# Node update and finish of a two-layer graph network: one chain of groups, or two chains half a group apart

**Trace summary.** How to read it: one execution, slowest core, us unless ns; L and a number is a source line. 1 busy time by engine, 2 the same in 40 slices (tenths; PEclk the granted TensorE clock), 3 DMA queues, 4 the chain that set the end, 5 groups by cost and what they waited for, 6 DMA issues and landing times. The chain is left out here.

```text
span 5347.9 us, 202779 instructions
## 1 busy us (share of the span) xinstructions
PE 4480.1 (84%) x82850; PEld 4399.7 (82%) x82850; DVE 3467.8 (65%) x5450; ACT 2722.6 (51%) x4613; POOL 1960.0 (37%) x1750
## 2 busy tenths in 40 slices
PE   3089999999999999999999999999444999999544
PEld 3089999999999999999999999999443999989433
DVE  4677676767676767676767676754233888888343
ACT  0166565656565656565656565665101777777100
POOL 0565555555555555555555555550000000000000
PEclk9899999999999999999999999999555999999555
DMA  9477777777777777777777777763101000000010
GB/s 386 162 268 238 228 236 226 234 227 238 227 234 233 235 229 239 228 235 230 237 229 235 233 234 232 236 214 114 26 24 27 9 9 9 9 10 9 20 31 22
DMA packets 466835, 895.82 MB, mean 168 GB/s; under 512 B 111431, under 2 KB 344129, under 8 KB 463601
## 3 DMA queue, kind: packets, MB, share of 16 engines
q1 hardware_dynamic: 372065, 602.89, 36.8%
q0 software_dynamic: 92752, 250.20, 13.8%
q10 hardware_dynamic: 1152, 29.90, 1.3%
HBM read 576.81 MB, written 306.04 MB: 165 GB/s over the span
## 5 line engine op out<-in xcount | busy, mean ns | idle before, releaser
L618 POOL DMA_INDIRECT dealt_dram<-dense,idx x1612 | 1846.3, 1145 | 1561.1 <-issue 1322.1
L674 ACT ACTIVATE tcopy<-bank 128x512 bf16<-128x512 bf16 x2600 | 1541.9, 598 | 1303.5 <-PE bank L798 1287.3
L752 PE MATMUL bank<-xin,oh 128*128 128x194 bf16 x7800 | 1145.5, 255 | 13.5 <-issue 9.9
L777 PE MATMUL bank<-xin,oh 128*128 128x194 bf16 x7644 | 1105.8, 253 | 0.0
L726 PE MATMUL bank<-wa_parts,tcopy 128*128 128x64 bf16 x15600 | 890.8, 194 | 5.4 <-issue 5.1
L795 PE MATMUL bank<-ident_b,oh 128*128 128x128 bf16 x5200 | 753.4, 227 | 169.1 <-ACT tcopy L674 73.6
L917 DVE TENSOR_TENSOR oh<-keys,iota_slot 128x1280 bf16<-128x1280 bf16 x520 | 498.5, 959 | 555.1 <-PE bank L755 549.8
L1576 ACT ACTIVATE n_adj<-bank 128x512 bf16<-128x512 f32 x1040 | 593.8, 597 | 262.3 <-PE bank L1592 262.0
L777 PEld LDWEIGHTS bank<-xin,oh 128*128 128x128 bf16 x7644 | 680.5, 118 | 1.0
L723 PE MATMUL bank<-xdw,tcopy 128*128 128x64 bf16 x7800 | 658.1, 194 | 1.8 <-issue 1.6
L752 PEld LDWEIGHTS bank<-xin,oh 128*128 128x128 bf16 x7800 | 643.6, 121 | 16.2 <-issue 11.7
(11 more groups left out here) (222 smaller groups left out, 8676.5 us busy)
## 6 DMA issues: line engine op xcount, KB each, us to landing
xin<-dealt_dram SPq DMA_DIRECT2D x520, 730.0 KB
dense<-edges SPq DMA_DIRECT2D x153, 768.0 KB
dense<-edges SPq DMA_DIRECT2D x51, 672.0 KB
dealt_dram<-src_sum ACTq DMA_DIRECT2D x8, 3650.0 KB, 60.0
dealt_dram<-dense,idx POOLq DMA_INDIRECT x1612
acc_dram<-dwin POOLq DMA_DIRECT2D x54, 130.0 KB
acc_dram<-src_sum SPq DMA_DIRECT2D x5, 1300.0 KB, 43.0
xdw<-xd_dram SPq DMA_DIRECT2D x52, 96.0 KB, 6.2
```

The costliest lines, as they stand in the source:

```text
L618: pool.indirect_dma_start(out=dealt[body % U], in_=dense[:, r, j, :], in_offset=None, out_offset=bass.IndirectOffsetOnAxis(ap=idx[:, body ...
L674: act.activation(tcopy[:, t % RT, :], tb[t % 2][:, 0:2 * P].bitcast(BF16), ACT.Copy)\
L752: pe.matmul(db[q][:, 0:W], rcv, edge_part(t, a), start=(b == 0 and a == 0), stop=(b == SELF and a == PARTS - 1), skip_group_check=True)
L777: last = pe.matmul(sbk[use % 2][:, b % 2 * W:(b % 2 + 1) * W], oh[:, c % RO, 0, :, k], edge_part(t, a), start=(q == 0 and a == 0), stop=(q ...
```

**Old kernel.**

| what | value |
|---|---|
| median of three runs | 5363.02 us (5362.89 to 5370.45) |
| the profiled execution: own time, span | 5349.52 us, 5347.9 us |
| TensorE, VectorE, ScalarE busy over the span | 84%, 65%, 51% |
| update: first transpose, last product with `u_t` | starts at 3787.33 us, ends its row at 4118.0 us |
| finish | from about 4985 us to the end of the span |

**Reference program.**

```python
# layer 0
h = silu(concat([edge, x[src], x[dst]]) @ W1_msg + b1_msg)
mean = segment_sum(h @ W2_msg + b2_msg, dst) / (1e-6 + count)
new = silu(concat([x, mean]) @ W1_upd + b1_upd) @ W2_upd + b2_upd
x1 = layernorm(x + new)
# layer 1: neighbour sums over both directions and the node itself
neigh = relu(segment_sum(concat([x1[j], ef, et]) @ W1.T + b1, i))
own = segment_sum(concat([x1[i], stf]), i) / max(cnt, 1)
out = layernorm(x1 + concat([neigh, own]) @ W2.T + b2)
```

**Modification.**

`Chain` holds one set of everything that a group uses: buffers, three of the PSUM banks (0 to 2 or 3 to 5), semaphores and a count of turns. Even groups go to chain 0, odd ones to chain 1. In phase e the first part of group e and the last part of group e-1 alternate on each engine, in an order written out in full. The seven-fold hardware loop is replaced by eight phases written out. Steps within a chain still follow one another in turns. Loads are issued two groups ahead. The update is cut after "res", the finish after "relu". In the finish x1 has a load of its own, later than that of the sums.

```diff
+class Chain:
+    def __init__(self, nc, sb, sem, bank, ctx, tag, z, names, acc_cols):
+        self.z, self.bank, self.rounds = z, bank[3 * z:3 * z + 3], (GROUPS_N + 1 - z) // 2
...
+        self.turns = Turns(sem(f"{tag}{z}_step"), sem(f"{tag}{z}_pass"), names)
...
+def phases(chains, phase):
+    for e in range(GROUPS_N + 1):
+        phase(e, chains[e % 2] if e < GROUPS_N else None, chains[(e + 1) % 2] if e else None)
...
+# layernorm_first: ln_sum ln_mean ln_cen ln_sq ln_var ln_eps; layernorm_second: ln_rec ln_out
...
 # update, TensorE
-            with pe.Fori(0, NB // KB) as e:
-                # sumh_t, msg, mean_t, upd1, hu_t, upd2, x1_t, y
+            def phase(e, f, g):
+                # f.sumh_t, f.msg, g.x1_t, f.mean_t, g.y, f.upd1, f.hu_t, f.upd2
 # update, ScalarE
-                # silu, ln_sqrt
+                # g.ln_sqrt, f.silu
 # update, VectorE
-                # sumh_c, cnt, rcnt, b2cnt, num, mean, mean_c, pre, hu_c, new, res, LayerNorm,
-                # x1_c, y_c, y_tab, y_1, y_rest1, y_2, y_3, y_parts
+                # g.layernorm_first, f.sumh_c, g.layernorm_second, f.cnt, f.rcnt, f.b2cnt, f.num, f.mean,
+                # g.x1_c, f.mean_c, g.y_c, g.y_tab, g.y_1, g.y_rest1, f.pre, g.y_2, g.y_3, f.hu_c,
+                # g.y_parts, f.new, f.res
 # finish, TensorE
-                # n1_t, n3_t, emb, relu_t, n2_t, out1, x1_t, out2
+                # g.relu_t, g.n2_t, f.n1_t, g.out1, f.n3_t, g.x1_t, f.emb, g.out2
 # finish, VectorE
-                # both, cnt, cmax, rcnt, n2, n2m, n3, n1_c, n3_c, b1cnt, acc2, srcy, selfy, sum, relu,
-                # relu_c, n2_c, o1, x1_c, bias, o2, res, LayerNorm
+                # f.both, f.cnt, f.cmax, g.relu_c, f.rcnt, f.n2, f.n2m, g.n2_c, f.n3, f.n1_c, g.o1, f.n3_c,
+                # g.x1_c, g.bias, g.o2, g.res, g.layernorm_first, f.b1cnt, f.acc2, f.srcy, f.selfy,
+                # g.layernorm_second, f.sum, f.relu
 # finish, loads
+                if f and e + 2 < GROUPS_N:
+                    f.turns.wait_after(sp, e // 2, "acc2")
+                    load_sums(f, e + 2)
+                if g:
+                    if e + 1 < GROUPS_N:
+                        g.turns.wait_after(sp, (e - 1) // 2, "res")
+                        load_x(g, e + 1)
+                    g.turns.wait_all(sp, (e - 1) // 2)
+                    sp.dma_start(node_rows(out, e - 1), g.res[:, :, :]).then_inc(g.stored, 16)
```

More of the change, by code:

```diff
@@ L1190, with per_node @@
                 "ln_eps", "ln_sqrt", "ln_rec", "ln_out")
+class Chain:
+    def __init__(self, nc, sb, sem, bank, ctx, tag, z, names, acc_cols):
+        self.z, self.bank, self.rounds = z, bank[3 * z:3 * z + 3], (GROUPS_N + 1 - z) // 2
+        self.ps = self.bank[0][:, 0:KB * D].rearrange("p (k d) -> p k d", d=D)
+        self.acc = sb(f"{tag}{z}_acc", [P, KB, acc_cols], c=ctx)
+        self.xr = sb(f"{tag}{z}_xr", [P, KB, D], c=ctx)
+        self.a, self.b, self.cen, self.sq, self.res = (
+            sb(f"{tag}{z}_{n}", [P, KB, D], c=ctx) for n in ("a", "b", "cen", "sq", "x1"))
+        self.t1, self.t2 = (sb(f"{tag}{z}_{n}", [D, KB * P], c=ctx) for n in ("t1", "t2"))
+        self.sc = sb(f"{tag}{z}_sc", [P, 8, KB], c=ctx)
+        self.loaded, self.stored = sem(f"{tag}{z}_loaded"), sem(f"{tag}{z}_stored")
+        self.turns = Turns(sem(f"{tag}{z}_step"), sem(f"{tag}{z}_pass"), names)
+    def per_node(self, n):
+        return self.sc[:, n, :].unsqueeze(2).to_broadcast([P, KB, D])
@@ new lines, in group_blocks, with layernorm_first @@
+def group_blocks(e):
+    return slice(e * KB, (e + 1) * KB)
+def phases(chains, phase):
+    for e in range(GROUPS_N + 1):
+        phase(e, chains[e % 2] if e < GROUPS_N else None, chains[(e + 1) % 2] if e else None)
+def layernorm_first(dve, h, q):
+    h.turns.wait_before(dve, q, "ln_sum")
+    dve.tensor_reduce(h.sc[:, 2, :], h.b[:, :, :], AX, ALU.add).then_inc(h.turns.sem, 1)
+    h.turns.wait_before(dve, q, "ln_mean")
+    dve.tensor_scalar(h.sc[:, 5, :], h.sc[:, 2, :], 1.0 / D, None, ALU.mult).then_inc(h.turns.sem, 1)
+    h.turns.wait_before(dve, q, "ln_cen")
+    dve.tensor_tensor(h.cen[:, :, :], h.b[:, :, :], h.per_node(5), ALU.subtract).then_inc(h.turns.sem, 1)
+    h.turns.wait_before(dve, q, "ln_sq")
+    dve.tensor_tensor(h.sq[:, :, :], h.cen[:, :, :], h.cen[:, :, :], ALU.mult).then_inc(h.turns.sem, 1)
+    h.turns.wait_before(dve, q, "ln_var")
+    dve.tensor_reduce(h.sc[:, 6, :], h.sq[:, :, :], AX, ALU.add).then_inc(h.turns.sem, 1)
+    h.turns.wait_before(dve, q, "ln_eps")
+    dve.tensor_scalar(h.sc[:, 3, :], h.sc[:, 6, :], 1.0 / D, 1e-5, ALU.mult, ALU.add).then_inc(h.turns.sem, 1)
@@ L1193, in update_nodes, with layernorm_second @@
+def layernorm_second(dve, h, q, per_store):
+    h.turns.wait_before(dve, q, "ln_rec")
+    dve.reciprocal(h.sc[:, 7, :], h.sc[:, 4, :]).then_inc(h.turns.sem, 1)
+    h.turns.wait_before(dve, q, "ln_out")
+    dve.wait_ge(h.stored, q * per_store + per_store)
+    dve.sem_inc(h.turns.passed, 1)
+    dve.tensor_tensor(h.res[:, :, :], h.cen[:, :, :], h.per_node(7), ALU.mult).then_inc(h.turns.sem, 1)
 def update_nodes(nc, sb, sem, bank, w, wt, wts, bb, bias, ident, table, y_tab, src_y, acc1_dram, x_rows, x_t, x1_dram, y_dram):
@@ L1203, in update_nodes @@
-        loaded, stored = sem("u_loaded"), sem("u_stored")
-        turns = Turns(sem("u_step"), sem("u_pass"), UPDATE_STEPS)
+        chains = [Chain(nc, sb, sem, bank, cn, "u", z, UPDATE_STEPS, D + 2) for z in range(2)]
+        for h in chains:
+            h.xt = sb(f"u{h.z}_xt", [D, KB * P], c=cn)
+            h.yp = sb(f"u{h.z}_yp", [P, KB, PARTS, D], BF16, c=cn)
+        weights = sem("u_weights")
         block = cn.enter_context(nc.Block())
@@ L1208, in broad @@
             return bb[:, n:n + 1, :].to_broadcast([P, KB, D])
-        def per_node(n):
-            return sc[:, n, :].unsqueeze(2).to_broadcast([P, KB, D])
         @block.sync
         def _(sp):
[L1215 to L1236, removed]
@@ new lines, in load @@
+            def load(h, e):
+                sp.dma_start(h.acc[:, :, :], node_rows(acc1_dram, e, HB, WH)).then_inc(h.loaded, 16)
+                sp.dma_start(h.xr[:, :, :], node_rows(x_rows, e)).then_inc(h.loaded, 16)
+                sp.dma_start(h.xt[:, :], x_t[:, bass.ds(e * (KB * P), KB * P)]).then_inc(h.loaded, 16)
+            def phase(e, f, g):
+                if f and e + 2 < GROUPS_N:
+                    f.turns.wait_after(sp, e // 2, "res")
+                    load(f, e + 2)
+                if g:
+                    g.turns.wait_all(sp, (e - 1) // 2)
+                    sp.dma_start(node_rows(x1_dram, e - 1), g.res[:, :, :]).then_inc(g.stored, 16)
+                    sp.dma_start(node_rows(y_dram, e - 1), g.yp[:, :, :, :].rearrange("p k a d -> p k (a d)"))\
+                        .then_inc(g.stored, 16)
@@ L1238, in _ @@
+            for h in chains:
+                sp.sem_inc(h.turns.sem, 1)
+                sp.sem_inc(h.stored, 32)
+                load(h, h.z)
+            sp.dma_start(w[:, :], wts).then_inc(weights, 16)
+            sp.dma_start(bb[:, :, :].rearrange("p a d -> p (a d)"), bias.to_broadcast([P, 7 * D])).then_inc(weights, 16)
+            phases(chains, phase)
+            for h in chains:
+                sp.wait_ge(h.stored, 32 * (h.rounds + 1))
         @block.gpsimd
         def _(pool):
-            pool.memset(src_y[:, :, :], 0.0).then_inc(turns.passed, 1)
+            pool.memset(src_y[:, :, :], 0.0).then_inc(chains[0].turns.passed, 1)
@@ new lines, in _, with phase @@
+            pe.wait_ge(weights, 32)
+            def phase(e, f, g):
+                p, q = e // 2, (e - 1) // 2
+                if f:
+                    pe.wait_ge(f.loaded, p * 48 + 48)
+                    f.turns.wait_before(pe, p, "sumh_t")
+                    transpose_blocks(pe, f.bank, lambda k: f.acc[:, k, 0:D], ident).then_inc(f.turns.sem, 1)
+                    f.turns.wait_before(pe, p, "msg")
+                    multiply_blocks(pe, f.bank, [(f.t1, wt(W2M))]).then_inc(f.turns.sem, 1)
+                if g:
+                    g.turns.wait_before(pe, q, "x1_t")
+                    transpose_blocks(pe, g.bank, lambda k: g.res[:, k, :], ident).then_inc(g.turns.sem, 1)
+                if f:
+                    f.turns.wait_before(pe, p, "mean_t")
+                    transpose_blocks(pe, f.bank, lambda k: f.a[:, k, :], ident).then_inc(f.turns.sem, 1)
+                if g:
+                    g.turns.wait_before(pe, q, "y")
+                    multiply_blocks(pe, g.bank, [(g.t1, wt(V1A))]).then_inc(g.turns.sem, 1)
+                if f:
+                    f.turns.wait_before(pe, p, "upd1")
+                    multiply_blocks(pe, f.bank, [(f.xt, wt(U1A)), (f.t2, wt(U1B))]).then_inc(f.turns.sem, 1)
+                    f.turns.wait_before(pe, p, "hu_t")
+                    transpose_blocks(pe, f.bank, lambda k: f.b[:, k, :], ident).then_inc(f.turns.sem, 1)
+                    f.turns.wait_before(pe, p, "upd2")
```

(232 more changed lines are left out.)

87 lines of the change are left out of this document (2 added, 85 removed).

**After the run.** The edit saved 2.9% of the run time.

The changed kernel takes 5205.69 us (median of four, 5202.85 to 5213.19) against 5362.95 us, the median of four of the kernel before. The ratio is 0.9712, with a 95% interval of 0.9696 to 0.9729: 157 us less. The profiled execution took 5213.19 us, with a span of 5211.5 us.

What follows compares the result with a forecast made beforehand. The prediction held that a strict series of turns, no engine, bounds the update and finish; savings of 85 and 72 us, 157 us off 5363, gave 5200 us, range 5120 to 5245.

Steps and rivals of the forecast that it cites:

- What bounds the stages: Update and finish: strict series of turns, no engine bounds; TensorE busy 47% and 46%, expected some 65% after the change.
- The length of a phase: Update and finish: from the fixed order of steps on each engine, about 34 us per update phase, 40 us per finish phase.
- The saving of each stage: Update 252 us against 337, 85 saved; finish 285 us against 360, 72 saved.
- The load of 5.5 us taken off the path of each finish group: Finish: a 5.5 us load lies on each group's path; loading two groups ahead takes it off.
- No effect outside the two stages: Whole kernel: only the update and the finish are touched; no time was counted for any other stage.
- The way to the other side: Unrolled turns make engines wait for instructions, 12 us more in each of 16 phases: 5400 us; slower 0.02.
- The granted clock: 0.5 in both stages, may be raised; little counted, as start-up float32 products took 419 ns at 1.0; if helpful, 5110 us.

**Why the prediction was right in its total, and where its steps were off.**

The forecast was 5200 us (5120 to 5245); 5205.69 us were measured. The main cause is the overlap of two groups in the update and the finish: the update went from 346.7 to 254.6 us and the finish from 361.0 to 273.5 us. With all the rest of the change but each group ended before the next began, they took 331.8 and 347.4 us, so the overlap is worth 77.2 and 73.9 us of that. The kernel without it took 1.0011 of the time before, because the stage between the two had become 28.5 us longer there. The forecast's total came out close by luck: the two stages saved more than it said, and a stage between them, which it left at nothing, took 27.8 us back. So each step has to be judged alone.

- **What bounds the stages: right.** The forecast read 47% and 46% of busy TensorE in a strict series of turns as latency that a second chain can fill. After the change the shares are 67% and 63%, where 65% was expected, with the same work.
- **The length of a phase (the stretch in which one group begins and the one before it ends), from the fixed order of steps: right, a little long.** The update's was put at 34 us and measured 32.9. The finish's was put at 40 and measured 38.2 us, in some phases 35.4. That the order and not the work sets it is shown by an exchange of two TensorE products in the finish, a 3.1 us one ahead of a 6.1 us one: phases of 33.8 to 34.0 us.
- **The saving of each stage: too small.** The sum had 85 us for the update and 72 us for the finish, 157 together; they saved 92.1 and 87.5 us, 179.6 together. In the update six phases of 32.9 us instead of 34 account for the difference. In the finish the first part took 21.8 us (22 forecast), the six phases 220.9 us (240 forecast), and the last part 30.8 us (23 forecast): two sizes off, in opposite directions. The forecast's sum of 285 us against 360 would be 75 us; its 72 comes out only if the 360 holds some 3 us of load ahead of the first group that the 285 leaves out.
- **The load of 5.5 us taken off the path of each finish group: mis-sized.** It stood in the chain of waits, but it ran beside the LayerNorm of the same group, and VectorE waited for it only 10.0 us in six groups. With early loads and no overlap a group took 49.1 us instead of 51.5, 2.4 us with all else that changed in that kernel.
- **No effect outside the two stages: wrong.** The neighbour stage between them, with unchanged code, went from 834.6 to 862.4 us. The eight phases written out put 1213 more instructions ahead of TensorE's loop of that stage. The kernel before, with 189 semaphore increments that nobody waits for put there and nothing else, showed 862.1 us; the changed kernel with 835 of them, which put the loop 2048 instructions (8 blocks of 256) behind its old place, showed 834.5 us. So the place of the loop costs 27.8 us, 2.1 us in each of its 13 iterations.
- **The way to the other side, written-out code that waits for instructions: right in kind, wrong in place.** It was feared in the 16 phases, with 12 us each. There it is not seen: written out but without overlap, the two stages still took 28.5 us less than before. It came in the loop behind them.
- **The granted clock: the inference fell.** From start-up products of 419 ns at a shown clock of 1.0 the forecast took it that a higher clock gives float32 products little. In the finish, 42 records took 6.06 us in a stretch with a granted clock of 0.78, and 9.16 us at 0.50: 3.1 us saved in such a phase. Inside that stretch 15 records stand in 1.50 us where the clock was 1.00 (2.4 GHz), 0.10 us each, and 8 where it was back at 0.50 (1.2 GHz), 0.19 us each: about twice the speed. It mattered little only because the clock stayed at 0.5 in the update and at 0.50 to 0.57 in the stretches of 25 us of the finish.

Stretches of the changed kernel, busy time and clock (first the length, then the engines with their records, then the granted clock), carry that last point:

```profile
5054.60:5060.60 6.00, 6.00 (x42) 5.84 (x42) 1.15 (x2) 0.00 (x0) 0.00 (x0) 0.78 0.00 0
...
5056.10:5057.60 1.50, 1.50 (x15) 1.50 (x15) 0.00 (x0) 0.00 (x0) 0.00 (x0) 1.00 0.00 0
...
5059.10:5060.60 1.50, 1.50 (x8) 1.34 (x7) 0.00 (x0) 0.00 (x0) 0.00 (x0) 0.50 0.00 0
...
5125.50:5134.70 9.20, 9.17 (x43) 8.98 (x42) 1.15 (x2) 0.00 (x0) 0.00 (x0) 0.50 0.01 2
```

The stretch of the start-up in the kernel before, on which the forecast leaned:

```profile
30.00:60.00 30.00, 29.65 (x139) 29.46 (x139) 6.36 (x15) 0.00 (x0) 0.00 (x0) 1.00 1.01 430
```

It shows 0.213 us per record, just like the 0.218 us at 0.50 (9.16 us for 42), and not the 0.10 us at 1.00 in the finish. So the clock shown in the start-up is not one that its durations bear out. Whether the clock was in fact low there, or something else held the products back while the DMA engines were fully busy (share 1.01), no run decides.

The sum that the runs support is 92.1 + 87.5 - 27.8 = 151.8 us, and 157.3 us were measured over the medians. The rest is within the scatter of the first stage, whose code is the same and which lies between 3780.3 and 3803.6 us in the profiles.

**What to carry to other kernels.**

Where neither engine is busy for more than half of a stage and each step waits for the one before, a second group in flight pays about what a walk through the order of steps on each engine gives; then move the long product of the starting group behind the short one that the ending group waits for. A load or a step in the chain of waits is worth only what stands between it and the next longest path beside it. When written-out code replaces a loop, compare the untouched stages too, and the count of instruction packets in each: a large loop behind it can have moved across one more block.

**What the runs showed of the hardware that was not expected.**

- TensorE's loop of about 2520 instructions in the neighbour stage (15496 matrix products and as many weight loads in 13 iterations are 2384 of them in each) is fetched anew in every iteration: the instruction queue moved 141 packets of 16.4 KB (2.31 MB) in the stage, some 11 per iteration, or 154 where the loop lay otherwise, which is one more per iteration. Each of these cost about 2.1 us (27.8 us / 13). Five of the eight profiled kernels have 154 packets and 860.8 to 863.1 us: the changed one, that with the update alone in two chains, that without overlap, that with the two products exchanged, and the kernel before with 189 increments. The three others have 141 and 832.6 to 834.6 us.
- The Trainium skill, "Runtime: NRT & Kernel Launch", section "Instruction fetch mechanics", says that the memory for instructions is refilled in blocks of 16 KiB (256 instructions), and that a taken branch to a place outside of it forces a fetch. The packets of 16.4 KB and their count per iteration agree. It calls the crossing of a block mostly hidden; here one block more cost 2.1 us per iteration, and the measurement decides.
- How those 27.8 us split is not settled. The profiles show 9.9 us more of issue, 9.9 us more of waiting for ScalarE and 9.6 us more of busy TensorE at a lower mean clock. Whether the last two follow from the fetch alone was not tried.
- A semaphore increment on TensorE, in a long row of them, costs about 0.15 us by estimate: 835 of them lengthened the update of the changed kernel by 116.3 us, 189 that of the kernel before by 16.5 us, and if the same part of both was hidden, (116.3 - 16.5) / 646 = 0.154 us.
- The clock rises in the middle of a run of float32 products in some phases of the finish and not in others with the same work. Ahead of the run of 42 records that took 9.16 us (at 5016.41 us) and ahead of that which took 6.06 us (at 5054.58 us) stood the same transposes of 3.12 us and the same product of 6.16 us, so what decides it stays open.
